# Dividing attention by its sums without transposes: the key sums of each head broadcast by matmuls with half-ones weights

## The chip, the cores and the metric

One core of a Trainium2 chip runs the whole program: TensorE (PE), VectorE (DVE), ScalarE (ACT), GpSimd (POOL) and the queues that issue DMAs. The metric is the device time of one execution in microseconds; the kernel before has three such runs, and one of them was profiled. A profile taken on this core names, for each instruction, its start, its length and what released it.

## The reference, cut to what matters

Sixteen sequences of 128 tokens, width 256, pass two layers: single-head cross attention, a slot-routing stage, then a 16-head cross attention with a two-matmul feed-forward, and last a mixture of eight experts. The change touches the 16-head attention alone. Per sequence it is:

```
q = x @ Wq + bq ; k = y @ Wk + bk ; v = y @ Wv + bv      # 128 x 256 each, 16 heads of 16
p[h] = softmax(q[h] @ k[h].T / 4)                        # 128 queries x 128 keys, per head
out  = concat_h(p[h] @ v[h])                             # 128 x 256
y2   = relu(out @ W1 + b1) @ W2 + b2
```

## The kernel before, in words

The sequences are worked in four groups of four (`GB = 4`). The steps of the 16-head attention of group n and the steps of the first layer for group n+1 are written into each other by hand, one list of calls per engine, in a hardware loop of `LAST` = 3 rounds; a fourth, shorter copy does the last group's attention alone (calls with `LAST`). Every engine runs its list in order, and counting semaphores tie the lists together: `s["ot"]`, say, counts finished divisions.

The attention of a group has eight **units**: unit u is sequence `bb = u // 2` and half `t = u % 2` of the heads, so eight heads. For each unit:

- POOL `spread_keys`, PE `score1` (scores of eight heads into two PSUM banks), DVE `shift` (maximum, then subtraction, lines 1120 and 1124), ACT `exp1` (L485), PE `turn_probs1` (eight transposes, L624), ACT `probs1_turned` (copy to `PQ`, L491), PE `attend1`.
- `attend1` (L620 is the line in the helper `mm` where each matmul is issued) multiplies, for each of eight heads, a weight block of 128 keys x 32 columns with the 128 x 128 probabilities. Columns 0 to 15 of the block are the head's values, 16 to 31 hold ones, so the 32 output rows are the head's 16 outputs and, 16 times, the sum of its exponentials. The output goes to 32 of the 128 PSUM rows (`32 * st`), so that four heads lie above each other, and the other four stand beside them (`at`). A float32 matmul is two passes on PE, each with its own weight load.
- DVE `divide`, once per sequence (two units): a transpose of the 128 x 512 output into `by_query` (L1128; blocks of 32 x 32), a reciprocal of the 16 sums (L1131), two multiplications (L1134), and a transpose back into `OT` (L1137).

`attend_bank` picks the PSUM bank that `attend1` writes and `divide` reads. In the loop a sequence's two units share a bank, and the first of them waits (`s["oq"]`) until DVE has read the sequence before. In the last group banks 2 and 7 alternate. After the last unit PE goes on with `hidden1` (rows with `OT,keep`), which waits for `s["ot"]`. ACT `value1` copies the value projection from PSUM into `V1`, between the ones that POOL had set at the start.

In the loop, DVE's list around the division is: shift 0, shift 1, maximum of the first layer, shift 2, `over_sum`, shift 3, `add_attention`, divide 0, `gather_stats`, shift 4, `norm`, shift 5, divide 1, shift 6, shift 7, `top`, divide 2, divide 3.

## Time and profile before

| what | value |
|---|---|
| runs of the kernel | 708.56, 709.32, 713.72 us; median 709.32 |
| the profiled execution | 708.56 us, of which 706.7 us are the span from first to last instruction |
| mean granted TensorE clock | 0.927 of full speed |
| the three rounds of the loop, from one start of the transposes of `XH3` to the next | 83.54, 181.23, 278.56 and 375.90 us |
| last group's attention, to the start of its `hidden1` | 375.90 to 418.53 us |
| experts, from the first gathered rows | 475.69 us to the end |

[...]

### The profile page before, as it was taken

What the parts mean: (1) busy time and instruction counts of PE and PEld (TensorE: products, weight loads), DVE (VectorE), ACT (ScalarE), POOL (GpSimd) and SP (SyncE); (2) the same over time, 40 slices, a digit from 0 to 9 for tenths busy, and PEclk for the clock granted to TensorE, in tenths of its full rate; (3) what the DMA queues carried; (4) which work ended last, traced back from release to release, by engine and by line L of the source; (5) the groups of instructions that cost most, each with busy time, mean ns of one, the idle gap of its engine ahead of it and who ended that gap; (6) DMA issues with size and microseconds to landing.
All of it is one profiled execution on the core that took longest, in us unless ns stands there. A gap on an engine that the chain in (4) does not pass through costs nothing.

```text
span 706.7 us, 10616 instructions
## 1 busy us (share of the span) xinstructions
PE 577.2 (82%) x3774; PEld 459.2 (65%) x3775; DVE 324.8 (46%) x821; ACT 220.7 (31%) x357; POOL 180.9 (26%) x151
## 2 busy tenths in 40 slices
PE   4968587789887898778997686219999999999993
PEld 3837445477554486444774445219999999999992
DVE  4344656756737738567463877561111111111110
ACT  1232045541354531456413531002222222222220
POOL 2100131200422002321002300043445444444422
PEclk9997899999998999998999998558999999999997
DMA  9900100000300001100001000265888888888831
GB/s 345 370 0 23 59 1 0 1 24 1 119 0 0 0 22 62 57 0 0 0 0 59 1 1 1 63 246 173 226 248 246 242 232 233 251 245 230 233 83 22
DMA packets 26376, 72.79 MB, mean 103 GB/s; under 512 B 4496, under 2 KB 18064, under 8 KB 21104
## 3 DMA queue, kind: packets, MB, share of 16 engines
q1 hardware_dynamic: 14352, 57.64, 23.0%
q0 software_dynamic: 7488, 10.39, 9.0%
q10 hardware_dynamic: 4512, 4.46, 1.9%
q8 instruction: 13, 0.21, 0.1%
q14 instruction: 11, 0.09, 0.0%
HBM read 62.84 MB, written 9.64 MB: 103 GB/s over the span
## 4 chain that ended last, share of the span: by engine, by line
PE 65%; issue 11%; DVE 9%; ACT 7%; DVEq 3%; POOL 3%; DMA 1%; POOLq 0%; ACTq 0%
PE ps L620 48%; PE ps L963 9%; PE ps L624 7%; ACT ring L485 2%; POOL var_xh L312 2%; DVE mx L1120 1%; DVE ring L1124 1%; ACT ring L491 1%; DVEq L1033 1%; POOL ring L369 1%; DVE XH L1001 1%; DVE arena L1032 1%; ACT arena L412 1%; ACT arena L442 1%; ACT L485 1%
## 5 line engine op out<-in xcount | busy, mean ns | idle before, releaser
L620 PE MATMUL ps<-keep,arena 128*128 128x128 f32 (+2 forms) x1344 | 165.6, 281 | 0.8 <-ACT arena L437 0.8
L620 PEld LDWEIGHTS ps<-keep,arena 128*128 128x128 f32 x1344 | 159.5, 193 | 6.4 <-ACT arena L437 4.6
L1393 DVE TENSOR_TENSOR keep<-keep,ps 128x512 f32<-128x512 f32 x39 | 26.9, 689 | 175.1 <-PE ps L620 175.1
L383 POOL DMA_INDIRECT out_x<-OT,row_no x39 | 61.7, 1583 | 113.9 <-ACT OT L598 90.4
L312 POOL TENSOR_TENSOR var_xh<-var_xh,minus_half 128x4 f32<-128x4 f32 x16 | 16.9, 1058 | 240.0 <-DVE var_xh L996 240.0
L620 PE MATMUL ps<-arena,keep 128*128 128x256 f32 (+1 forms) x184 | 71.0, 538 | 5.9 <-DVE arena L1060 2.8
L963 PE MATMUL ps<-w2e,keep 128*128 x312 | 73.6, 379 | 0.0
L1120 DVE TENSOR_REDUCE mx<-ps 128x8 f32<-128x1024 f32 x32 | 39.0, 1217 | 56.3 <-PE ps L620 56.3
L963 PEld LDWEIGHTS ps<-w2e,keep 128*128 128x128 f32 x312 | 56.4, 190 | 6.1
L587 ACT COPY keep<-ps 128x256 f32<-128x256 f32 x39 | 14.6, 373 | 146.4 <-PE ps L624 146.4
L624 PEld LDWEIGHTS ps<-keep,ring 128*128 128x128 f32 x256 | 30.2, 149 | 43.1 <-ACT ring L485 39.5
L325 POOL TENSOR_TENSOR ring<-arena,keep 128x512 f32<-128x512 f32 x32 | 33.2, 1040 | 93.8 <-PE ps L620 93.8
L620 PEld LDWEIGHTS ps<-arena,keep 128*128 128x128 f32 x184 | 38.1, 214 | 28.2 <-issue 19.1
L624 PE MATMUL ps<-keep,ring 128*128 128x128 f32 x256 | 37.4, 293 | 22.6 <-ACT ring L485 22.6
L620 PE MATMUL ps<-ring,arena 64*128 64x512 f32 x128 | 39.6, 699 | 15.3 <-DVE ring L1124 12.2
L491 ACT COPY ring<-ps 128x1024 f32<-128x1024 f32 x32 | 32.4, 1012 | 55.6 <-PE ps L624 55.6
L375 POOL DMA_INDIRECT keep<-normed,row_no x39 | 38.6, 991 | 15.0 <-issue 11.3
L1124 DVE TENSOR_TENSOR ring<-ps,mx 128x1024 f32<-128x1024 f32 x32 | 39.2, 1225 | 2.4
L485 ACT ACTIVATE ring<-ring 128x1024 f32<-128x1024 f32 x32 | 34.1, 1065 | 14.6 <-DVE ring L1124 14.5
L620 PE MATMUL ps<-arena 128*128 128x128 f32 (+2 forms) x192 | 33.4, 327 | 5.7 <-DVE arena L1104 3.1
L620 PEld LDWEIGHTS ps<-arena 128*128 128x128 f32 x192 | 28.1, 203 | 13.8 <-DVE arena L1104 4.7
L591 ACT ACTIVATE keep<-ps 128x512 f32<-128x512 f32 x39 | 23.3, 598 | 41.1 <-PE ps L620 41.1
(201 smaller groups left out, 738.3 us busy)
## 6 DMA issues: line engine op xcount, KB each, us to landing
arena<-in_w SPq DMA_DIRECT2D x39, 1024.0 KB, 5.4
w2e<-in_w SPq DMA_DIRECT2D x8, 512.0 KB, 22.8
keep<-in_keep SPq DMA_DIRECT2D x1, 3075.0 KB, 18.9
ring<-in_fold SPq DMA_DIRECT2D x1, 2112.0 KB, 10.7
arena<-in_x SPq DMA_DIRECT2D x4, 512.0 KB, 3.4
arena<-in_ctxT SPq DMA_DIRECT2D x4, 512.0 KB, 3.8
out_x<-X ACTq DMA_DIRECT2D x4, 512.0 KB, 3.1
normed<-XH ACTq DMA_DIRECT2D x4, 512.0 KB, 4.0
```

Of the source, the lines that this page charges most:

```text
L312: pool.tensor_tensor(var[name][:, :], var[name][:, :], minus_half[:, :], ALU.pow).then_inc(s["rs_" + name], 1)
L325: pool.tensor_tensor(KB[u % 2], KT[:, t, bb * S:(bb + 1) * S].unsqueeze(1).broadcast_to([P, HT4, S]), kept("head_mask").unsqueeze(2).broad ...
L375: pool.indirect_dma_start(out=XI[t % DEEP], out_offset=None, in_=xh_d, in_offset=bass.IndirectOffsetOnAxis(ap=row_no[:, t:t + 1], axis=0)) ...
L383: pool.indirect_dma_start(out=out_d, out_offset=bass.IndirectOffsetOnAxis(ap=row_no[:, t:t + 1], axis=0), in_=YO[t % DEEP], in_offset=None ...
L485: act.activation(PP[u % 2], PP[u % 2], ACT.Exp, scale=float(HD) ** -0.5).then_inc(s["exp"], 1)
L491: act.copy(PQ[u % 2], ps[:, 5:7, :].rearrange("p t (h n) -> p (t h) n", h=4)).then_inc(s["pt"], 1)
L620: ins = pe.matmul(out, w, m, start=(k == 0), stop=(k == len(pairs) - 1))
L624: return pe.transpose(out, t, ident)
L963: ins = pe.matmul(Y_PS[r % 2], HA[r % 2][:, k * P:(k + 1) * P], w2e[:, bass.ds(at + k * D, D)], start=(k == 0), stop=(k == INTER // P - 1))
L1120: dve.tensor_reduce(mx[u % 2][:, :], sc, AXX, ALU.max)
L1124: dve.tensor_tensor(PP[u % 2], sc, mx[u % 2][:, :].unsqueeze(2).broadcast_to([P, HT8, S]), ALU.subtract).then_inc(s["sub"], 1)
L1393: dve.tensor_tensor(HA[r % 2], HA[r % 2], ps[:, 2 * (r % 2) + 1, :], ALU.mult).then_inc(act_ok, 1)
```

## The change

The output of `attend1` no longer carries the sums in rows that must be transposed. Heads are paired: `V1` now holds for each pair two blocks of 32 columns, the even head's values in columns 0 to 15 with zeros in 16 to 31, and the odd head's the other way. Two matmuls that accumulate in PSUM give 32 rows with both heads' outputs, in the order that `OT` wants. Two more, with the constant `ones_half` (ones in 16 of 32 columns) as weights, give the sums in the same rows, beside them. So each unit has 16 matmuls in place of 8. DVE's `divide` now runs per unit, eight times a group: a reciprocal of 128 x 128 sums from PSUM and one multiplication from PSUM straight into `OT`. The bank is 7 for units 0 to 6, in the last group too, and each of units 1 to 6 waits for the division of the unit before (`s["ot"]`); unit 7 uses bank 0. POOL sets `V1` to zeros in place of ones; ACT's `value1` is two copies of half the columns; the first constant transfer is 64 columns longer.

```diff
-            def attend1(n, u, last=False):
+            def attend1(n, u):
                 bb, t = u // 2, u % 2
                 pe.wait_ge(s["pt"], UNITS * n + u + 1)
-                if not t and bb and attend_bank(bb, last) == attend_bank(bb - 1, last):
-                    pe.wait_ge(s["oq"], GB * n + bb)
-                if not t and last and bb >= 2:
-                    pe.wait_ge(s["oq"], GB * n + bb - 1)
-                for o in range(2):
-                    for st in range(4):
-                        at = (2 * t + o) * S
-                        ins = mm(ps[32 * st:32 * st + 32, attend_bank(bb, last), at:at + S], [(VS[:, bb, HT8 * t + 2 * st + o, :], PQ[u % 2][:, 2 * st + o, :])])
+                if 0 < u < UNITS - 1:
+                    pe.wait_ge(s["ot"], UNITS * n + u)
+                for st in range(4):
+                    out = ps[32 * st:32 * st + 32, attend_bank(u), :]
+                    mm(out[:, 0:S], [(V1[:, bb, o, 32 * (4 * t + st):32 * (4 * t + st) + 32], PQ[u % 2][:, 2 * st + o, :]) for o in range(2)])
+                    ins = mm(out[:, S:2 * S], [(kept("ones_half", 2)[:, o, :], PQ[u % 2][:, 2 * st + o, :]) for o in range(2)])
                 ins.then_inc(s["ot_ps"], 1)
-            def divide(n, b, last=False):
-                dve.wait_ge(s["ot_ps"], UNITS * n + 2 * b + 2)
-                dve.transpose(by_query[:, :], bank(attend_bank(b, last))).then_inc(s["oq"], 1)
-                settle()
-                q = by_query.rearrange("p (t o k n) -> p t o k n", t=KD, o=2, k=4)
-                dve.reciprocal(head_sum.rearrange("p (t o k) -> p t o k", t=KD, o=2), q[:, :, :, :, HD])
-                settle()
-                for t in range(KD):
-                    dve.tensor_tensor(heads_out[:, t * P:(t + 1) * P].rearrange("p (k o n) -> p o k n", k=4, o=2), q[:, t, :, :, 0:HD],
-                                      head_sum[:, t * HT8:(t + 1) * HT8].rearrange("p (o k) -> p o k", o=2).unsqueeze(3).broadcast_to([P, 2, 4, HD]), ALU.mult)
-                settle()
-                dve.transpose(OT[:, :, b * S:(b + 1) * S], split(heads_out[:, :], KD)).then_inc(s["ot"], 1)
+            def divide(n, u):
+                bb, t = u // 2, u % 2
+                dve.wait_ge(s["ot_ps"], UNITS * n + u + 1)
+                o = attend_bank(u)
+                dve.reciprocal(rc[u % 2][:, :], bank(o)[:, S:2 * S])
+                settle()
+                dve.tensor_tensor(OT[:, t, bb * S:(bb + 1) * S], bank(o)[:, 0:S], rc[u % 2][:, :], ALU.mult).then_inc(s["ot"], 1)
...
             def value1(n):
                 act.wait_ge(s["v1_ps"], n + 1)
-                act.copy(VS[:, :, :, 0:HD], halves(5).rearrange("p t (h n) -> p t h n", n=HD)).then_inc(s["v1"], 1)
+                for o in range(2):
+                    half = lambda v: v.rearrange("p t (h n) -> p t h n", n=32)[:, :, :, o * HD:(o + 1) * HD]
+                    ins = act.copy(half(V1[:, :, o, :]), half(halves(5)))
+                ins.then_inc(s["v1"], 1)
```

DVE's list changes with it. In the loop the order is now: shift 2, divide 0, `over_sum`, shift 3, `add_attention`, divide 1, `gather_stats`, shift 4, `norm`, divide 2, shift 5, divide 3, shift 6, divide 4, shift 7, `top`, divide 5, 6, 7. In the last group it is shift u, then divide u-2.

On PE, in the loop, unit 1's part before; `ps<-ring,V 32x128` is one attend matmul and `L624` the transposes of unit 2 ahead of it:

```order
L624 MATMUL ps<-keep,ring 128x128 [waits s_pt,s_exp]
L624 MATMUL ps<-keep,ring 128x128 x7
L620 MATMUL ps<-ring,V 32x128 [waits s_pt]
L620 MATMUL ps<-ring,V 32x128 x7
L751 REGISTER_ALU
L620 MATMUL ps<-ring,arena 128x512 [waits s_sub,s_kb]
L620 MATMUL ps<-ring,arena 128x512
```

And now, where `ps<-ring,keep 32x128` is a matmul with `ones_half`:

```order
L622 MATMUL ps<-keep,ring 128x128 [waits s_pt,s_exp]
L622 MATMUL ps<-keep,ring 128x128 x7
L618 MATMUL ps<-ring,V 32x128 [waits s_ot,s_pt]
L618 MATMUL ps<-ring,V 32x128
L618 MATMUL ps<-ring,keep 32x128 x2
L618 MATMUL ps<-ring,V 32x128 x2
L618 MATMUL ps<-ring,keep 32x128 x2
L618 MATMUL ps<-ring,V 32x128 x2
L618 MATMUL ps<-ring,keep 32x128 x2
L618 MATMUL ps<-ring,V 32x128 x2
L618 MATMUL ps<-ring,keep 32x128 x2
L749 REGISTER_ALU
```

The unit has a second wait, s_ot, and its 16 matmuls stand grouped by the 32 output rows that they write: four for the first 32 rows, four for the next. Before, each matmul wrote other rows than the one ahead of it.

On DVE, in the loop, from a division to the register step that opens shift 5, before:

```order
L1128 STREAM_TRANSPOSE by_query<-ps 128x512 [waits s_ot_ps]
L1131 RECIPROCAL head_sum<-by_query 128x16
L1134 TENSOR_TENSOR heads_out<-by_query,head_sum 128x2x4x16 x2
L1137 STREAM_TRANSPOSE OT<-heads_out 128x2x128
L994 BN_AGGR mv_xh<-stat_xh 128x2 x4
L996 TENSOR_SCALAR var_xh<-mv_xh 128x4
L1119 REGISTER_ALU
L1120 TENSOR_REDUCE mx<-ps 128x8 [waits s_sc_ps]
L1124 TENSOR_TENSOR ring<-ps,mx 128x1024 [waits s_pt_ps]
L1001 TENSOR_SCALAR arena<-arena,mv_xh,var_xh 128x256 [waits s_rs_xh2]
L1001 TENSOR_SCALAR arena<-arena,mv_xh,var_xh 128x256 x3
L1119 REGISTER_ALU
```

And now:

```order
L1126 RECIPROCAL rc<-ps 128x128 [waits s_ot_ps]
L1128 TENSOR_TENSOR OT<-ps,rc 128x128
L990 BN_AGGR mv_xh<-stat_xh 128x2 x4
L992 TENSOR_SCALAR var_xh<-mv_xh 128x4
L1115 REGISTER_ALU
L1116 TENSOR_REDUCE mx<-ps 128x8 [waits s_sc_ps]
L1120 TENSOR_TENSOR ring<-ps,mx 128x1024 [waits s_pt_ps]
L997 TENSOR_SCALAR arena<-arena,mv_xh,var_xh 128x256 [waits s_rs_xh2]
L997 TENSOR_SCALAR arena<-arena,mv_xh,var_xh 128x256 x3
L1126 RECIPROCAL rc<-ps 128x128 [waits s_ot_ps]
L1128 TENSOR_TENSOR OT<-ps,rc 128x128
L1115 REGISTER_ALU
```

The transposes are gone, the reciprocal reads 128 x 128 from PSUM, and another division stands between `norm` (L1001 before, L997 now) and shift 5.

## Rows read from the trace of the kernel before

**Rows 1.** The page, part 1.
```profile
PE 577.2 (82%) x3774; PEld 459.2 (65%) x3775; DVE 324.8 (46%) x821; ACT 220.7 (31%) x357; POOL 180.9 (26%) x151
```

**Rows 2.** The page, the chain that ended last, by engine.
```profile
PE 65%; issue 11%; DVE 9%; ACT 7%; DVEq 3%; POOL 3%; DMA 1%; POOLq 0%; ACTq 0%
```

**Rows 3.** Windows of PE, L620 alone: length, busy (passes running or starting), clock, DMA.
```profile
208.76:208.80 0.04, 0.03 (x4) 1.00 0.00 0
...
208.89:208.94 0.05, 0.05 (x8) 1.00 0.00 0
...
209.11:209.16 0.05, 0.05 (x12) 1.00 0.00 0
```

**Rows 4.** Chain, expert stage: full-width passes of 128 columns.
```profile
483.91 3.57 PE ps L620 x32
```

**Rows 5.** L751, PE's sequencer (durations, first and last start).
```profile
L751 PEldq ALU_OP  x1: 32/32/32, 202.5 to 202.5; - x1
```

**Rows 6.** Window of PE from that instant to the score's start.
```profile
202.51:205.60 3.09, 3.09 (x19) 1.00 0.00 0
```

**Rows 7.** Groups on DVE by shape: a shift's second step, the division, norm, a long reciprocal.
```profile
L1124 DVE TENSOR_TENSOR ring<-ps,mx 128x1024 f32<-128x1024 f32 x32 | 39.2, 1225 | 2.4
...
L1128 DVE STREAM_TRANSPOSE by_query<-ps 128x512 f32<-128x512 f32 x16 | 11.4, 711 | 9.8 <-PE ps L620 9.7
L1001 DVE TENSOR_SCALAR arena<-arena,mv_xh,var_xh 128x256 f32<-128x256 f32 x32 | 11.0, 407 | 5.7 <-POOL var_xh L312 5.7
...
L1134 DVE TENSOR_TENSOR heads_out<-by_query,head_sum 128x128 f32<-128x128 f32 x32 | 8.4, 304 | 1.2
L1137 DVE STREAM_TRANSPOSE OT<-heads_out 128x256 f32<-128x256 f32 x16 | 7.1, 445 | 1.2
L1066 DVE RECIPROCAL arena<-arena 128x256 f32<-128x256 f32 x4 | 7.0, 1753 | 0.3
...
L1131 DVE RECIPROCAL head_sum<-by_query 128x16 f32<-128x16 f32 x16 | 4.1, 254 | 1.4
```

**Rows 8.** Timeline of PE, second round of the loop: start, length, releaser.
```profile
208.77 0.64 PE L620 MATMUL ps<-ring,V 128*32 128x128 f32 x16
209.34 0.66 PE L624 MATMUL ps<-keep,arena 128*128 128x128 f32 x4
...
222.22 2.08 PE L620 MATMUL ps<-ring,arena 64*128 64x512 f32 x4 [4.06 <-DVE ring L1124]
...
239.90 1.09 PE L624 MATMUL ps<-keep,ring 128*128 128x128 f32 x8 [1.49 <-ACT ring L485]
...
242.11 0.65 PE L620 MATMUL ps<-ring,V 128*32 128x128 f32 x16 [0.55 <-ACT ring L491]
242.68 7.21 PE L620 MATMUL ps<-OT,keep 128*128 128x384 f32 x32
```

**Rows 9.** Timeline of DVE, the same round.
```profile
211.11 1.22 DVE L1120 TENSOR_REDUCE mx<-ps 128x8 f32<-128x1024 f32 x1 [1.70 <-PE ps L620]
...
216.76 0.70 DVE L1128 STREAM_TRANSPOSE by_query<-ps 128x512 f32<-128x512 f32 x1
...
218.98 0.38 DVE L994 BATCH_NORM_AGGREGATE mv_xh<-stat_xh 128x2 f32<-128x6 f32 x4
...
219.54 1.22 DVE L1120 TENSOR_REDUCE mx<-ps 128x8 f32<-128x1024 f32 x1
...
230.86 1.18 DVE L1120 TENSOR_REDUCE mx<-ps 128x8 f32<-128x1024 f32 x1
```

**Rows 10.** Windows after the gap, rounds 1, 2, 3: each engine's busy time, then the clock.
```profile
125.80:132.20 6.40, 6.29 (x40) 3.63 (x40) 4.60 (x8) 3.52 (x5) 3.00 (x2) 0.73 0.01 3
...
222.20:228.60 6.40, 6.38 (x36) 4.37 (x36) 3.60 (x6) 2.63 (x4) 3.00 (x2) 0.52 0.00 0
...
319.20:325.60 6.40, 6.36 (x40) 4.23 (x40) 4.08 (x7) 3.05 (x5) 3.00 (x2) 0.63 0.00 0
```

**Rows 11.** Timeline of PE, the last group's end.
```profile
418.53 7.21 PE L620 MATMUL ps<-OT,keep 128*128 128x384 f32 x32
```

More of the change, by code:

```diff
@@ L168, in build @@
         mx = [sb(f"mx{n}", [P, HT8]) for n in range(2)]
-        by_query = sb("by_query", [P, 2 * D])
-        head_sum = sb("head_sum", [P, NH])
-        heads_out = sb("heads_out", [P, D])
+        rc = [sb(f"rc{n}", [P, P]) for n in range(2)]
         gl = sb("gl", [P, B, NE])
@@ L340, in _ @@
             roots_in(0)
[L341 removed]
+            pool.memset(V1[:, :, :, :], 0.0).then_inc(v1_zero, 1)
             pool.wait_ge(rows_in, 16)
@@ L915, in _ @@
                 if u:
-                    attend1(LAST, u - 1, last=True)
-            attend1(LAST, UNITS - 1, last=True)
+                    attend1(LAST, u - 1)
+            attend1(LAST, UNITS - 1)
             hidden1(LAST)
@@ L1273, in _ @@
                 shift(n, 2)
+                divide(n, 0)
                 over_sum(n + 1)
@@ L1276, in _ @@
                 add_attention(n + 1)
-                divide(n, 0)
+                divide(n, 1)
                 gather_stats("xh2")
@@ L1280, in _ @@
                 norm(n + 1, X0, XH0, D, "xh2")
+                divide(n, 2)
                 shift(n, 5)
-                divide(n, 1)
+                divide(n, 3)
                 shift(n, 6)
+                divide(n, 4)
                 shift(n, 7)
                 top(n + 1)
-                divide(n, 2)
-                divide(n, 3)
+                divide(n, 5)
+                divide(n, 6)
+                divide(n, 7)
                 shares(n + 1)
@@ L1302, in _ @@
                 shift(LAST, u, 0 if u % 2 else 3)
-                if u >= 3 and u % 2:
-                    divide(LAST, u // 2 - 1, last=True)
-            divide(LAST, GB - 1, last=True)
+                if u >= 2:
+                    divide(LAST, u - 2)
+            divide(LAST, UNITS - 2)
+            divide(LAST, UNITS - 1)
             route(0, B - GB)
@@ L1433 @@
     col = lambda w: tiles(w.reshape(-1, 1))[:, :, 0]
+    half = np.zeros((P, 2, 32), np.float32)
+    half[:, 0, :HD] = 1
+    half[:, 1, HD:] = 1
     keep = packed(KEEP, KEEP_N, {
-        "ident": np.eye(P, dtype=np.float32), "ones": np.ones((P, P), np.float32),
+        "ident": np.eye(P, dtype=np.float32), "ones": np.ones((P, P), np.float32), "ones_half": half,
         "head_mask": np.tile(np.kron(np.eye(HT4, dtype=np.float32), np.ones((HD, 1), np.float32)), (2, 1)),
```

18 lines of the change are left out of this document (7 added, 11 removed).

## The prediction

> **What bounds the kernel now.** I read the busy shares first: PE 82%, DVE 46%, ACT 31% [rows 1]. The chain of waits agrees: 65% of it is PE, 9% DVE, 7% ACT [rows 2]. So in most stages a microsecond more on PE is a microsecond more in all, and one less on DVE is worth nothing, except where PE waits for DVE. To find such places I went through PE's timeline in the second round of the loop: the one long gap is 4.06 us before a score at 222.22, released by DVE's shift 4 [rows 8]. On DVE's side this is a stretch without idle time that holds `add_attention`, the first division and shift 4 [rows 9]. The gap has a second price: the score behind it takes 2.08 us, and in the 6.4 us behind it the granted clock is 0.52 (0.73 and 0.63 in the first and third round) [rows 8, 10].
>
> **DVE's part.** An old division is 711 + 254 + 2 x 304 + 445 ns of instructions [rows 7], and from its start at 216.76 to the next instruction at 218.98 it takes 2.22 us [rows 9]; 16 of them. A new one is a reciprocal of 128 elements per row and a multiplication of 128. The trace has reciprocals of 16 (254 ns) and 256 elements (1753 ns) [rows 7]: (1753 - 254) / 240 = 6.25 ns per element, so 254 + 112 x 6.25 = 954 ns. The multiplication has the size of the old ones: 304 ns; a settle between, as between the old ones, some 0.07. Together 1.32 us, and 32 of them: 42.2 in place of 35.5 us, so DVE does about 7 us more. What counts is where. At shift 4, 1.32 stands in place of 2.22: 0.9 saved in the stretch for which PE waits. Divide 0 goes ahead of shift 3, where DVE idles 1.70 us before 211.11 [rows 9]: covered. Divide 2 comes to stand ahead of shift 5, and divides 5, 6, 7 behind `top`.
>
> **PE's part.** A unit has 16 matmuls of two passes, so 32 passes in place of 16. What a pass costs depends on how many run at once. Full-width passes of the same 128 columns: 32 in 3.57 us, 0.112 each [rows 4]. The old unit ran four at a time: 4 passes run in the first window, 8 in the next, since the first four have not ended, then 12 [rows 3]; starts come in bursts of four, one burst per 0.11 to 0.13 us. [...]
>
> [...]
>
> [...]
>
> **The sum, second round.** (1) Unit 0 ends 0.88 later, and so shift 3 starts 0.88 later than 211.11. (2) The divisions save 0.9 before shift 4, so it starts at 219.54 as before, and the score behind it at about 222.1. (3) PE's gap there shrinks, since units 1 and 2 and what was held up before them fill it: from 4.06 to some 1.7 us. A gap of 1.49 us, ahead of 239.90, leaves the eight transposes behind it at 1.09 us, their time at full clock [rows 8], so I take it that the clock doesn't fall. (4) Then score, transposes and the rows' transposes take half as long as in the slow stretch. Shift 5 starts 0.4 later (divide 2 is ahead of it), but shift 6, which before waited for the slow PE until 230.86 [rows 9], starts at 219.54 + 2.5 + 1.4 + 1.3 + 2.5 + 1.3 = 228.5, some 2.3 earlier (a shift is twice 1.22 and a settle; `norm` four times 0.41 less what overlaps, 1.4 [rows 7]). (5) Units 3 to 5 and waits for ACT take back most: the transposes of unit 7 come 0.7 earlier. (6) Unit 6 now waits for divide 5, which follows `top`: it starts 0.5 earlier than before. (7) It and unit 7 (at 242.11 before [rows 8]) each take 0.88 more with nothing beside them, and unit 7's copy no longer sets its start: `hidden1`, at 242.68 before [rows 8], starts at 243.3, **+0.6**. Behind it PE is busy nearly without a break, so that stays.
>
> In the first and third round the slow stretch cost less: 6.4 x (0.73 - 0.52) = 1.3 and 6.4 x (0.63 - 0.52) = 0.7 us less [rows 10]. What the clock gives back is smaller by that: +1.9 and +1.3. The three rounds: **+3.8**.
>
> **The last group** has no other work. DVE sets its pace: shift 2.5 and divide 1.3 are 3.8 a unit, where it was 2.5 + 1.1 on paper and more with its waits. PE's score, transposes (1.09 [rows 8]) and attend stay just below. The wait of unit u for divide u-1 costs nothing there: that division is done while ACT exponentiates. It starts with unit 0, 0.9 later; from shift 3 on little is added, since the old DVE also waited at times; at the end units 6 and 7 come one behind the other. `hidden1` of this group, at 418.53 before [rows 11], comes **1.6** later.
>
> ACT's second copy and the 64 columns more of the constants lie beside longer waits: 0. The sum is 3.8 + 1.6 = +5.4 us on 708.56, the profiled run's own time (706.7 of it the span), or 709.3 + 5.4 = **714.7 us** against the median.
>
> **The rivals.**
> 1. *All four row groups still run at once.* +0.44 a unit. Then `hidden1` starts 0.8 earlier in the second round (the 2 x 0.44 at its end go, and what leads up to it too), in the others 0.5 later and 0.1 earlier, and the last group ends 0.4 later: within 0.5 us of now, **709 us**. For it: nothing in the old unit shows a limit to the look-ahead.
> 2. *The look-ahead frees its places in order*, so the first group holds up the third: 16 steps, +1.32 a unit. The same walk gives +2.5 in the second round, +3.8 and +3.2 in the others, +4.1 in the last: **723 us**, slower than before. It decides the sign as soon as a unit needs over 10 steps or so.
> 3. *No overlap between groups*, 29 steps: PE becomes the bound of every unit. The walk gives +12.8 in the second round, 40.4 in all three, and 15.5 in the last: **765 us**.
> 4. *Faster*: the slow stretches go, and unit cost is at its lower bound, with a reciprocal shorter than 954 ns. Shift 4 would come earlier by that too. At most 2.7 us a round, **701 us**.
>
> That the change doesn't do what it says, that is, that the matmuls don't double, the order of PE's list excludes.
>
> **How the numbers follow.** Forecast (10 to 14 steps) 0.33, rival 1 0.27, rival 2 0.20, rival 3 0.15, rival 4 0.05. A measurement here can tell about 1% (7 us, so 702.2 to 716.4) from no change. Faster: rival 4, 0.05. Slower: rivals 2 and 3 and the upper quarter of the forecast, 0.43. The same: 0.52. The range leaves out rivals 3 and 4, 0.20 in all: from 706 (rival 1 with the reciprocal at its best) to 728 (rival 2 with the clock still falling after the gap, some 1.5 us a round more).
>
> **What the changed profile would show.** The new unit's 32 passes in about 1.5 us (1.1 in rival 1, 2.0 in rival 2, 3.4 in rival 3); the reciprocal of 128 at 0.95; PE's gap before the score behind shift 4 under 2 us and the clock there at 1.00; unit 6 released by DVE's multiplication behind `top`; `hidden1` of the last group about 5.4 us later. I am wrong if the steps of a unit are others, or if the clock falls elsewhere because of new gaps in the last group.

## The result: 4% slower, and the profile after

The changed kernel takes 739.8 us (median of four runs, 737.38 to 744.55) against 710.7 of the kernel before: ratio 1.0414, 95% interval 1.0347 to 1.0483. The forecast was 714.7 us with a range from 706 to 728, so it was wrong. Medians here and below are over all runs of a kernel; the ratios leave out runs over 1.5% above the fastest of their kernel, and only two of the experiments have such runs ("second bank" two of twelve, "divide first" three of twelve). The profiled execution took 736.18 us, its span is 734.3 in place of 706.7: 27.6 us more.

The page after, part 1 (busy time of each engine) and the chain that ended last, by engine. Before these were [rows 1, 2]:

```profile
PE 628.2 (86%) x4286; PEld 514.6 (70%) x4287; DVE 334.3 (46%) x805; ACT 222.0 (30%) x361; POOL 180.9 (25%) x151
...
PE 70%; issue 10%; DVE 8%; ACT 4%; POOL 3%; DVEq 2%; DMA 1%; POOLq 0%; ACTq 0%
```

PE is busy 51 us longer, and its share of the chain is 5 points up. DVE's busy time is 9.5 us up (about 7 were expected) and its share of the chain is down. So the loss is on PE. The groups of part 5 that are new:

```profile
L618 PE MATMUL ps<-ring,V 128*32 128x128 f32 x512 | 64.0, 278 | 1.5 <-DVE OT L1128 1.5
L618 PE MATMUL ps<-ring,keep 128*32 128x128 f32 x512 | 63.5, 273 | 0.0
...
L1126 DVE RECIPROCAL rc<-ps 128x128 f32<-128x128 f32 x32 | 30.6, 955 | 28.9 <-PE ps L618 28.9
```

The two PE rows overlap in time, so their 64.0 and 63.5 us don't add up: a unit lasts 2.39 us (below), and 32 of them 76 us, where 32 x 0.57 = 18 us stood before [rows 8]. PE waits 1.5 us in all for the divisions, so the new wait in front of each unit costs next to nothing. Where the 2.39 us come from shows in PE's timeline of unit 0 in the second round (start, length, tile; `V` is a value pass, `keep` a pass with `ones_half`):

```profile
214.51 0.62 PE L618 MATMUL ps<-ring,V 128*32 128x128 f32 x4
214.97 0.27 PE L618 MATMUL ps<-ring,keep 128*32 128x128 f32 x1
214.97 0.30 PE L618 MATMUL ps<-ring,V 128*32 128x128 f32 x1
215.08 0.27 PE L618 MATMUL ps<-ring,keep 128*32 128x128 f32 x1
215.11 0.27 PE L618 MATMUL ps<-ring,V 128*32 128x128 f32 x1
215.19 0.27 PE L618 MATMUL ps<-ring,keep 128*32 128x128 f32 x1
...
216.26 0.27 PE L618 MATMUL ps<-ring,V 128*32 128x128 f32 x1
216.37 0.60 PE L618 MATMUL ps<-ring,keep 128*32 128x128 f32 x4
216.90 0.33 PE L622 MATMUL ps<-keep,arena 128*128 128x128 f32 x1
```

The program has four V passes and four `keep` passes for the first 32 rows, then the same for the next. The first four run alone. From 214.97 on, the `keep` passes of one row group run beside the V passes of the next. This goes on until 216.26, and at 216.37 the last four `keep` passes are alone again. That is 4 + 4 + 4 + 4 + 4 = **20 steps** of 0.11 to 0.13 us; the unit takes 216.90 - 214.51 = 2.39 us where it took 0.57 [rows 8]. Windows over the same stretch (length, busy, passes running or starting, clock):

```profile
214.45:214.95 0.50, 0.44 (x4) 1.00 0.00 0
214.95:215.43 0.48, 0.48 (x10) 1.00 0.00 0
215.43:215.90 0.47, 0.47 (x12) 1.00 0.00 0
...
216.36:216.88 0.52, 0.52 (x8) 1.00 0.00 0
```

The granted clock is 1.00 all the while. In the old unit 12 passes were under way in a twentieth of a microsecond [rows 3].

To compare kernels without what differs by chance outside, I take from each profile **four stretches**: in each round from the start of unit 0's transposes to the start of `hidden1`, and the same in the last group. Before, they are 33.96, 34.93, 34.53 and 28.34 us; after, 39.63, 39.63, 39.64 and 35.62. That is 22.8 us of the 27.6. Of the other 4.8, 3.0 are one stage of the third round, at 301.57. It took 6.69 us at a granted clock of 0.55, where the same stage took 3.67 us at 1.00 before, at 291.12:

```profile
301.57 6.69 PE L618 MATMUL ps<-arena,qk 128*128 128x512 f32 x8 [1.26 <-ACT arena L402]
```

### The profile page after: what moved, and what is told of

Read it like the earlier page. It is cut to its first block, busy times and chain, and to the rows that moved or that the text cites. A ratio compares the mean times of both kernels' runs of the same rounds, so it can differ in the third digit from the quotient of the medians.

```text
span 734.3 us, 11628 instructions
## 1 busy us (share of the span) xinstructions
PE 628.2 (86%) x4286; PEld 514.6 (70%) x4287; DVE 334.3 (46%) x805; ACT 222.0 (30%) x361; POOL 180.9 (25%) x151
## 4 chain that ended last, share of the span: by engine, by line
PE 70%; issue 10%; DVE 8%; ACT 4%; POOL 3%; DVEq 2%; DMA 1%; POOLq 0%; ACTq 0%
PE ps L618 54%; PE ps L959 9%; PE ps L622 7%; POOL var_xh L307 1%; ACT ring L483 1%; DVE mx L1116 1%; DVEq L1029 1%; DVE ring L1120 1%; POOL ring L364 1%; DVE rc L1126 1%; DVE XH L997 1%; DVE arena L1028 1%; ACT arena L407 1%; ACT L483 1%; DMA arena<-in_x 1%
## 5 line engine op out<-in xcount | busy, mean ns | idle before, releaser
L618 PE MATMUL ps<-ring,V 128*32 128x128 f32 x512 | 64.0, 278 | 1.5 <-DVE OT L1128 1.5
L618 PE MATMUL ps<-ring,keep 128*32 128x128 f32 x512 | 63.5, 273 | 0.0
L618 PEld LDWEIGHTS ps<-ring,keep 128*32 128x32 f32 x512 | 56.0, 110 | 0.0
L618 PEld LDWEIGHTS ps<-ring,V 128*32 128x32 f32 x512 | 45.5, 109 | 6.3 <-issue 6.3
L622 PEld LDWEIGHTS ps<-keep,ring 128*128 128x128 f32 x256 | 28.6, 143 | 26.9 <-ACT ring L483 22.6
L622 PE MATMUL ps<-keep,ring 128*128 128x128 f32 x256 | 35.5, 283 | 9.9 <-ACT ring L483 9.9
L1126 DVE RECIPROCAL rc<-ps 128x128 f32<-128x128 f32 x32 | 30.6, 955 | 28.9 <-PE ps L618 28.9
L618 PE MATMUL ps<-ring,arena 64*128 64x512 f32 x128 | 36.4, 647 | 5.2 <-ACT arena L478 3.2
```

The source lines that it names most:

```text
L618: ins = pe.matmul(out, w, m, start=(k == 0), stop=(k == len(pairs) - 1))
L622: return pe.transpose(out, t, ident)
L1126: dve.reciprocal(rc[u % 2][:, :], bank(o)[:, S:2 * S])
```

## Experiments

A **row group** is here one of the four groups of 32 output rows. The theory at the start: the order of the passes is the whole cause. Rivals: the doubling of the passes in any order; the single bank with its waits; strict program order, in which no pass starts ahead of one that stands before it in the program (29 steps for the changed unit, the count of rival 3). Every kernel was timed against the kernel before on the same chip. "Steps" are counted from the theory that was formed after the first four runs (it stands behind "before, grouped"). The unit runs from its first pass to the next work, at a granted clock of 1.00, and the stretches are those of one profile each.

| kernel | steps | unit, us | three rounds, us | last group | median, us | ratio to before |
|---|---|---|---|---|---|---|
| before | 4 | 0.57 | 33.96 34.93 34.53 | 28.34 | 711 to 714 | |
| changed | 20 | 2.39 | 39.63 39.63 39.64 | 35.62 | 739.80 | 1.0414 (1.0347 to 1.0483) |
| rows inner | 8 | 1.01 | 34.39 34.24 35.51 | 28.06 | 713.95 | 1.0018 (0.9981 to 1.0056) |
| pairs inner | 8 | 1.04 | 34.53 34.54 34.41 | 28.14 | 712.04 | 0.9988 (0.9954 to 1.0021) |
| two by two | 12 | 1.47 | 35.06 35.07 35.07 | 31.25 | 719.27 | 1.0121 (1.0064 to 1.0177) |
| before, grouped | 4 | 0.60 | 33.95 35.01 33.97 | 32.42 | 717.71 | 1.0079 (1.0041 to 1.0116) |
| six, then two | 14 | 1.74 | 36.11 36.10 36.11 | 31.29 | 724.10 | 1.0147 (1.0096 to 1.0198) |
| no sums | 4 | 0.57 | 33.08 32.32 32.79 | 28.87 | 715.12 | 1.0015 (0.9992 to 1.0039) |
| before, twice | 8 | 1.01 | 36.42 35.22 36.18 | 31.37 | 723.50 | 1.0144 (1.0099 to 1.0189) |
| before, twice, grouped | 20 | 2.39 | 42.00 40.35 40.34 | 35.74 | 741.46 | 1.0409 (1.0335 to 1.0484) |
| shift earlier | 8 | 1.01 | 33.56 33.55 33.55 | 29.99 | 716.83 | 1.0048 (1.0022 to 1.0075) |
| second bank | 8 | 1.01 | 33.68 33.67 33.67 | 28.06 | 708.44 | 0.9951 (0.9914 to 0.9987) |
| divide first | 8 | 1.01 | 32.95 32.95 32.96 | 28.07 | 706.64 | 0.9934 (0.9900 to 0.9968) |
| before, reordered | 4 | 0.58 | 34.56 34.74 35.84 | 28.58 | 718.12 | 1.0083 (1.0047 to 1.0120) |

### The order alone

**Rows inner.** The same 16 matmuls, the row groups innermost:

```diff
-                for st in range(4):
-                    out = ps[32 * st:32 * st + 32, attend_bank(u), :]
-                    mm(out[:, 0:S], [(V1[...], PQ[...]) for o in range(2)])
-                    ins = mm(out[:, S:2 * S], [(kept("ones_half", 2)[:, o, :], PQ[...]) for o in range(2)])
+                for kind in range(2):
+                    for o in range(2):
+                        for st in range(4):
+                            lhs = kept("ones_half", 2)[:, o, :] if kind else V1[...]
+                            ins = pe.matmul(ps[32 * st:32 * st + 32, attend_bank(u), kind * S:(kind + 1) * S], lhs, PQ[...], start=(o == 0), stop=(o == 1))
```

> The changed kernel with the same 16 matmuls of an attend unit in another order: V for the even heads on row groups 0, 1, 2, 3, then V for the odd heads on 0 to 3, then ones_half likewise, so that neighbouring matmuls write different rows. [...] Rival 1 (doubling): the 32 passes cost 2.4 us a unit in any order; time 735 to 743. Rival 2 (strict program order): 17 steps, 2.06 us a unit, time about 728. Rival 3 (coupling): what costs is the one PSUM bank and the wait of each unit for the division of the unit before; then a gap released by the division stands before most attend units and the time stays above 725.

Its timeline of unit 1 in the second round, and the score behind shift 4:

```profile
216.31 0.64 PE L778 MATMUL ps<-ring,V 128*32 128x128 f32 x16
216.77 0.62 PE L778 MATMUL ps<-ring,keep 128*32 128x128 f32 x16
217.32 1.13 PE L618 MATMUL ps<-ring,arena 64*128 64x512 f32 x4
...
223.89 2.08 PE L618 MATMUL ps<-ring,arena 64*128 64x512 f32 x4 [2.10 <-DVE ring L1121]
```

32 passes in 1.01 us. The order alone takes back 22.3 of the 22.8 us in the stretches and brings the time to 713.95, as before. The time expected (697 to 712) was too low. Three causes of the loss are ruled out: a price of 32 passes that no order changes, the strict order (2.06 us a unit), and the one bank with its waits.

**Pairs inner.** As above, but `o` inside `st`, so four passes per row group:

```diff
                 for kind in range(2):
-                    for o in range(2):
-                        for st in range(4):
+                    for st in range(4):
+                        for o in range(2):
```

> The changed kernel with the V matmuls of all four row groups first (both halves of a pair one behind the other, so four passes per row group), then the ones_half matmuls likewise. Theory (order, four waiting places): 11 steps, 1.37 us a unit, 8 to 11 us slower than the version with the row groups innermost. With eight waiting places it would be 9 steps (1.15 us), with two 18 (2.17 us); strict program order 25 steps (2.97 us, slower than now). Doubling: 2.4 us as now.

The unit takes 1.04 us, not 1.37: 8 steps. Four passes one behind the other on the same rows cost next to nothing (0.03 us a unit). **This refutes four waiting places in all**, with which the count of 20 had come out right.

**Two by two.** Row groups 0 and 1 take turns for all their passes, then 2 and 3:

```diff
+                for two in range(2):
                 for kind in range(2):
                     for o in range(2):
-                        for st in range(4):
+                        for st in (2 * two, 2 * two + 1):
```

> [...]
1.47 us, 12 steps, not 14. A whole unit in its timeline:

```profile
215.43 0.63 PE L779 MATMUL ps<-ring,V 128*32 128x128 f32 x8
215.89 0.28 PE L779 MATMUL ps<-ring,keep 128*32 128x128 f32 x2
215.90 0.30 PE L779 MATMUL ps<-ring,V 128*32 128x128 f32 x2
216.00 0.28 PE L779 MATMUL ps<-ring,keep 128*32 128x128 f32 x2
...
216.36 0.61 PE L779 MATMUL ps<-ring,keep 128*32 128x128 f32 x8
216.90 0.70 PE L618 MATMUL ps<-ring,arena 64*128 64x512 f32 x2
```

Row groups 2 and 3 start (215.90) just as row groups 0 and 1 start their fifth passes (215.89). In the changed kernel it was the same: 214.97 for both.

**Before, grouped.** The old eight matmuls, both of a row group together:

```diff
-                for o in range(2):
-                    for st in range(4):
+                for st in range(4):
+                    for o in range(2):
                         at = (2 * t + o) * S
```

> The kernel before with only the order of its own eight matmuls of a unit changed: both of a row group one behind the other, so four passes per group; nothing is added. Theory (order, four waiting places): 7 steps in place of 4, 0.91 us in place of 0.57 a unit, time 5 to 11 us above the kernel before: 715 to 721. Strict program order: 13 steps, 1.6 us a unit, 735 or more. Doubling or coupling: no difference, 709 to 711.

```profile
216.77 0.66 PE L620 MATMUL ps<-ring,V 128*32 128x128 f32 x16
217.36 0.70 PE L620 MATMUL ps<-ring,arena 64*128 64x512 f32 x2
```

0.59 us: still four steps. The time went up by 0.8% all the same, but not in the units, which explain about 32 x 0.02 = 0.7 us; that 717.71 lies in the 715 to 721 expected is luck. The edit itself adds no step. In the profile the last group has 32.42 us in place of 28.34, since the clock was low in it: the transposes of units 0, 1, 4 and 7 and the score of unit 2 ran at a granted clock of 0.50 (transposes in 1.76 to 1.97 us, the score in 2.08, where those at 1.00 took 1.09 and 1.13). The mean clock of this kernel's runs is 0.908 to 0.919, that of the kernel before 0.912 to 0.927. Why the clock falls more often here stays open.

**The theory after four runs:** each group of 32 output rows holds four passes, one running and three waiting. A fifth pass for the same rows stands at the door, and behind it the whole program. It gives 4 steps for the old unit in either order, 8 for pairs inner, for groups of eight 3 x 4 + 8 = 20 (each group starts four steps behind the one ahead), and for two by two 4 + 8 = 12. All of these were known when it was formed, so it needed a new case.

**Six, then two.** Three matmuls (six passes) per row group, then the fourth of each. By the theory a row group starts two steps behind the one ahead, the last at step 6. Its six passes end at 12, two more follow: 14.

```diff
-                for kind in range(2):
-                    for o in range(2):
-                        for st in range(4):
+                for part in ((0, 1, 2), (3,)):
+                    for st in range(4):
+                        for k in part:
+                            kind, o = k // 2, k % 2
```

> The changed kernel with the order of a unit's 16 matmuls changed to three per row group (V even, V odd, ones_half even: six passes), row group after row group, and then the fourth (ones_half odd) of each: two passes per row group. The first four runs showed 8 steps for the version with groups of four passes (unit 1.04 us), where four waiting places in all would have given 11. Theory now (places per row group): each row group holds four passes, one running and three waiting; a fifth for the same rows stands at the door and holds up all that is behind it in the program. Counted: 14 steps, 14 x 0.114 + 0.12 = 1.71 us a unit (the version now 20 steps, 2.39; two by two 12 steps, 1.47 measured). With three places per row group 17 steps (2.06 us), with five 11 (1.37 us), with eight waiting places in all 11 to 12. Rival: only runs of eight passes are slow for another reason (the switch between V and ones_half weights); then 8 to 9 steps, 1.05 to 1.15 us. Time about 722 us by the theory.

```profile
219.44 0.66 PE L779 MATMUL ps<-ring,V 128*32 128x128 f32 x6
219.90 0.27 PE L779 MATMUL ps<-ring,keep 128*32 128x128 f32 x1
...
220.57 0.68 PE L779 MATMUL ps<-ring,keep 128*32 128x128 f32 x8
221.18 0.70 PE L618 MATMUL ps<-ring,arena 64*128 64x512 f32 x2
```

1.74 us against 1.71 expected; three places would have made 2.06, five 1.37. The first row says it too: six V passes start before the first `keep`, four of row group 0 and two of row group 1. The rival (only runs of eight passes are slow, for another reason) said 1.05 to 1.15 us and falls. The time, 724.1 (two runs), is near the 722 expected. Whether the chip counts passes or instructions (the page of the changed kernel counts 4286 passes and 4287 weight loads, so four passes are some eight instructions) was not tried, nor whether the places go with the output rows or with something else that differs between the row groups, nor passes of another length or type.

### The two halves of the change apart

**No sums**: DVE's new division with PE's old amount of work.

```diff
-                for kind in range(2):
+                for kind in range(1):
...
-                dve.reciprocal(rc[u % 2][:, :], bank(o)[:, S:2 * S])
+                dve.reciprocal(rc[u % 2][:, :], ones)
```

> DVE's part of the change alone: the changed kernel with the row groups innermost, without the eight ones_half matmuls, so a unit has 16 passes as before; the reciprocal reads a constant tile of ones in place of the sums, so the output is not divided by the sums. All the rest of DVE's new division stands (two instructions per unit, one bank, the waits). Theory (DVE's part gains what PE's doubling costs): unit 0.57 us, PE's gap ahead of the score behind shift 4 about 2 us in place of 4.06, time 700 to 706 us, 1 to 2% under the kernel before on the same chip. Rival (the division's part is worth nothing, other work hides it): 711 to 714 us, as before.

PE's gaps in the second round:

```profile
219.37 0.65 PE L778 MATMUL ps<-ring,V 128*32 128x128 f32 x16 [0.74 <-DVE OT L1129]
222.55 1.13 PE L618 MATMUL ps<-ring,arena 64*128 64x512 f32 x4 [2.54 <-DVE ring L1121]
...
227.50 1.13 PE L618 MATMUL ps<-ring,arena 64*128 64x512 f32 x4 [1.35 <-DVE ring L1121]
```

The gap of 4.06 us [rows 8] isn't gone, it is split: 0.74 + 2.54 + 1.35 = 4.63 us. DVE saved 0.9 us ahead of shift 4 and got divide 2 (1.3 us) ahead of shift 5. What it gains is that the scores behind the pieces take 1.13 us, but for one of 1.47 us in the first round, where the score behind the old gap took 2.01 to 2.08: the three stretches lose 5.2 us (103.4 to 98.2). In the whole time the gain doesn't show (ratio 1.0015, where 700 to 706 us were expected): 3 us more lie behind the last `hidden1`, where the experts may get other rows since the attention isn't divided, and the rest in stages between the stretches. How much of that belongs to the division stays open.

**Before, twice**: PE's doubling with the old division, the row groups innermost. Each attend matmul is issued twice.

```diff
-                for o in range(2):
+                for o in (0, 0, 1, 1):
                     for st in range(4):
```

> PE's part of the change alone, in the good order: the kernel before with each round of four attend matmuls (one per row group) issued twice, the second writing the same values again, so 32 passes a unit with the row groups innermost; DVE's division is the old one. Theory (places per row group): 8 steps, 1.03 us a unit, +0.44 us for each of 32 units, of which some is hidden in the gap of 4.06 us ahead of the score behind shift 4: 5 to 12 us above the kernel before. Rival (PE has room for the 32 passes): no difference.

Unit 1.01 us, time 9.5 us above the kernel before: the doubling costs what eight steps cost. The last group alone pays 3.0 of the 7.4 us in the stretches, part of it at a granted clock of 0.50 (the attend unit at 418.61 took 1.94 us there, where one at 1.00 took 1.08). Against this run "rows inner" tells what the new division is worth when PE has the 32 passes anyway: 7.0 us in the stretches (139.2 to 132.2), and about 9 us in the time (ratios 1.0144 and 1.0018). So in a good order the new division pays for the doubled passes, and no more.

**Before, twice, grouped**: the same, in the changed kernel's order.

```diff
-                for o in (0, 0, 1, 1):
-                    for st in range(4):
+                for st in range(4):
+                    for o in (0, 0, 1, 1):
```

> PE's part of the change alone, in the changed kernel's order: the kernel before with every attend matmul issued twice (the second writes the same values again), grouped by row group, so eight passes on the same 32 rows one behind the other, as in the changed kernel; DVE's division and the bank waits are the old ones. Theory (places per row group, order the whole cause): 20 steps, 2.39 us a unit as in the changed kernel; the stretches and the time as there or a little longer, since the DVE part gave 0 to 5 us: 738 to 748 us. Rival (the changed kernel's new waits and its one bank have a part in the loss): 725 to 732 us.

```profile
223.24 2.46 PE L620 MATMUL ps<-ring,V 128*32 128x128 f32 x32
225.63 1.13 PE L620 MATMUL ps<-ring,arena 64*128 64x512 f32 x4
```

2.39 us a unit and 741.46 us (two runs): the whole loss, without any of the new waits, the new bank or the new division. This kernel has no `ones_half` and accumulates nothing over two matmuls, so neither the change of weights nor the accumulation is the cause. The bad order costs 18 us more than a good one (741.46 to 723.50).

### Looking for a version that beats both

**Shift earlier.** With rows inner, PE still waited 1.18 us (for ScalarE's copy) and 2.10 us (for shift 4) in the second round, while DVE had no idle time from 213.6 to 228.7. So what can wait was moved behind shift 5:

```diff
                 shift(n, 3)
-                add_attention(n + 1)
+                add_attention(n + 1, (0,))
                 divide(n, 1)
-                gather_stats("xh2")
                 shift(n, 4)
-                norm(n + 1, X0, XH0, D, "xh2")
+                add_attention(n + 1, (1,))
+                gather_stats("xh2")
                 divide(n, 2)
                 shift(n, 5)
+                norm(n + 1, X0, XH0, D, "xh2")
```

> The changed kernel with the row groups innermost and DVE's list in the loop reordered: shift 3, first half of add_attention, divide 1, shift 4, second half, statistics, divide 2, shift 5, and only then norm; on PE the transposes of norm's result move behind score 6, and ScalarE's copy of them behind the exponentials of unit 5. Nothing is added or left out. Theory (in this stretch DVE is the bound, from 216.0 to 228.7 us without idle time, and what can wait must go behind shift 5): attend 2 loses its 1.2 us gap, score 6 starts some 1.4 us earlier, and the stretches of half clock behind the gap shrink; 1.5 to 2.5 us a round, time 705 to 709 us where the version with the row groups innermost has 713.95. Rival (the gaps only move, behind the wait of turn_x2, hidden or top): within 2 us of 713.95.

```profile
221.55 1.13 PE L618 MATMUL ps<-ring,arena 64*128 64x512 f32 x4 [1.00 <-DVE ring L1121]
...
225.08 0.65 PE L778 MATMUL ps<-ring,V 128*32 128x128 f32 x16 [1.38 <-DVE OT L1129]
...
227.51 1.13 PE L618 MATMUL ps<-ring,arena 64*128 64x512 f32 x4 [1.35 <-DVE ring L1121]
```

The gaps moved and shrank a little: 3.5 us less in the three stretches than rows inner (100.7 against 104.1). The time didn't follow: 716.83, slower than before. In this profile stages outside the stretches, whose code is the same, took 2.8 us more than with rows inner, and the last group 1.9 us more. Over all profiles but that without sums the span less the four stretches lies between 574.9 and 583.0 us; the profile of the kernel before, the fastest of its first three runs, is the one with 574.9. A gain of 3 us can hide in that. The pieces that were looked at come from the clock (6.69 us at 0.55 in place of 3.67 at 1.00, above); whether all of it does was not shown.

**Second bank.** Unit 3 of each round writes bank 1, which `add_attention` has read by then, and divide 2 goes behind `norm`:

```diff
-            return 7 if u < UNITS - 1 else 0
+            return 1 if u == 3 and not last else 7 if u < UNITS - 1 else 0
...
+                if u == 3 and not last:
+                    pe.wait_ge(s["var_xh2"], n + 2)
```

> The reordered version (row groups innermost, shift 4 and shift 5 earlier, norm behind shift 5) with one thing more: unit 3 of each round writes bank 1, free by then, in place of 7, so it waits for the statistics (bank 1 read by add_attention) and not for divide 2; divide 2 moves behind norm, and unit 4 waits for divide 2, hidden for divide 3. Theory (what is left of PE's gaps in this stretch comes from the one bank: 1.38 us ahead of unit 3): the stretch from the transposes of unit 0 to hidden1, 33.55 us in each round of the reordered version, 34.0 to 34.9 in the kernel before and 39.63 in the changed one, comes to about 32.5; the time 3 us under the reordered version's 716.83, so about 714. Rival: DVE is the bound there, and the gap moves behind shift 6; stretch 33.2 to 33.6, no difference in time.

The stretch stayed (33.67 where "shift earlier" had 33.55), as the rival had it: PE now waited for `norm` instead.

```profile
226.67 1.09 PE L622 MATMUL ps<-keep,arena 128*128 128x128 f32 x8 [1.50 <-DVE arena L1003]
```

Yet the time was 708.44, 0.5% under the kernel before. Against "shift earlier" the last group (28.06, there 29.99) and the stages between (5.2 us less) account for it; their code is the same, so no run shows it to be a gain of the second bank. Why PE waited shows on DVE, where `norm` took 2.81 us:

```profile
223.81 2.81 DVE L1003 TENSOR_SCALAR arena<-arena,mv_xh,var_xh 128x256 f32<-128x256 f32 x4
```

The view by source line of the same four (shortest, median and longest in ns, first and last start):

```profile
L1003 DVE TENSOR_SCALAR arena<-arena,mv_xh,var_xh x4: 401/402/1837, 223.8 to 226.2; 128x256 f32<-128x256 f32 x4
```

Three of its instructions took 0.40 us and one 1.84. On POOL an addition ran meanwhile:

```profile
223.50 2.00 POOL L329 TENSOR_TENSOR X<-X,rows 128x1024 f32<-128x1024 f32 x1
```

**Divide first.** Divide 2 back ahead of `norm`, so that `norm` starts when POOL is nearly done; on PE and ScalarE unit 5's part goes ahead of the first layer's:

```diff
                 shift(n, 5)
-                norm(n + 1, X0, XH0, D, "xh2")
                 divide(n, 2)
+                norm(n + 1, X0, XH0, D, "xh2")
...
-                turn_x2(n + 1)
                 turn_probs1(n, 5)
+                turn_x2(n + 1)
                 attend1(n, 4)
```

> The version with the second bank, with divide 2 ahead of norm on DVE, and the transposes of unit 5 ahead of turn_x2 on PE (ScalarE's copies likewise). In the version with the second bank the first of norm's four instructions took 1.84 us where the others took 0.40; POOL's addition to X0 ran beside it, from 223.50 to 225.50, and PE waited 1.50 us for norm. Theory (that instruction was held up by POOL's): moved behind divide 2 it starts at about 225.1, norm takes 1.6 to 2.0 us in place of 2.81, and the stretch to hidden1 is 32.7 to 33.3 in place of 33.67. Rival: DVE's load up to shift 6 is what counts, stretch 33.5 or more. Time 705 to 709, by the granted clock's chance; the kernel before was 712.4 to 714 in its runs.

```profile
227.69 1.57 DVE L1003 TENSOR_SCALAR arena<-arena,mv_xh,var_xh 128x256 f32<-128x256 f32 x4
```

And on PE, the transposes that wait for it:

```profile
229.31 1.10 PE L622 MATMUL ps<-keep,arena 128*128 128x128 f32 x8 [0.47 <-DVE arena L1003]
```

`norm` takes 1.57 us (1.6 to 2.0 expected), the gap for it 0.47 in place of 1.50, and the stretch is 32.95, as expected. **706.64 us, ratio 0.9934 (0.9900 to 0.9968)**: this version beats the kernel before by 0.7% and the changed one by more than 4%. The 0.7% is small: with the three slowest of the twelve runs, 714.1 to 714.2 us, counted in, the means are 0.5% apart. Its stretches are 4.8 us shorter than before (126.9 against 131.8), about the 4.5 us between the medians; its mean clock is higher too (0.926 to 0.945, before 0.916 to 0.927). PE's gaps are shorter, which may be the reason; no run shows it.

**Before, reordered.** Would the new lists have done that without the new division? (On PE and ScalarE the lists change as in "divide first".)

```diff
-                add_attention(n + 1)
+                add_attention(n + 1, (0,))
                 divide(n, 0)
-                gather_stats("xh2")
                 shift(n, 4)
-                norm(n + 1, X0, XH0, D, "xh2")
+                add_attention(n + 1, (1,))
+                gather_stats("xh2")
                 shift(n, 5)
                 divide(n, 1)
+                norm(n + 1, X0, XH0, D, "xh2")
```

> The kernel before, with its own attend matmuls, its own division and its own banks, and only the lists reordered as in the improved version: first half of add_attention, divide 0, shift 4, second half, statistics, shift 5, divide 1, norm; on PE turn_x2 behind the transposes of unit 5, ScalarE's copies likewise. Theory (the gain of the improved version over the kernel before comes from this order, not from the division without transposes, since doubling PE's passes costs what the shorter division gives): the gap of 4.06 us ahead of score 5 goes to 2.0 to 2.5, the stretch from 34.5 to 31.5 to 33, time 1 to 1.5% under the kernel before: 702 to 707 us. Rival (the division without transposes is what pays once its order of passes is right): stretch 34 or more, time within 0.5% of the kernel before.

```profile
222.65 1.13 PE L620 MATMUL ps<-ring,arena 64*128 64x512 f32 x4 [2.46 <-DVE ring L1124]
...
227.42 1.38 PE L620 MATMUL ps<-ring,arena 64*128 64x512 f32 x4 [2.04 <-DVE ring L1124]
```

No: the gap is only split (2.46 + 2.04), the four stretches sum to 133.7 us (131.8 before), and the time is 718.12, 0.8% above the kernel before. My theory on this run was wrong, and the rival's "within 0.5%" was missed too. So the gain doesn't come from the lists alone. Nor do the lists alone gain with the new division ("shift earlier"); "divide first" has the second bank besides, and which part gives how much was not taken apart.

## Why the prediction was wrong

**The step that failed** is the look-ahead in "PE's part": "With a look-ahead of 16 passes, refilled as passes start, two groups run at first, three from the second step, the fourth from the fifth step: 12 steps." The 16 was read from PE's sequencer [rows 5, 6]. It is true of the sequencer: it had done the register step of a score 16 passes early. But how far ahead the sequencer was did not tell how far passes start out of order. The limit that fits the measured units is four passes per row group (4, 8, 12, 14 and 20 steps in 0.57, 1.01, 1.47, 1.74 and 2.39 us), and the unit took 20 steps and 2.39 us where 12 steps and about 1.5 us were forecast. The old unit couldn't show it, since its four row groups took turns and none ever had more than two passes one behind the other [rows 3]. So the evidence in hand bounded the limit from below only. The prediction said as much in rival 1 ("nothing in the old unit shows a limit"), but then filled in the sequencer's number. Between 8 and 29 steps there was no row to choose by, and the range should have reached up to at least half of the way from 12 to 29 steps.

**The sizes once the steps are right** held in sum, in part by luck. The version with two by two has just 12 steps, and the forecast for 12 was +5.4 us: measured 719.27 against 713.06, +6.2, and +4.7 in the stretches. But the parts differ: +1.8 in the three rounds (+3.8 forecast) and +2.9 in the last group (+1.6 forecast). The unit took 1.47 us (about 1.5 forecast, from 0.57 [rows 8] and 0.88), the gap ahead of the score behind shift 4 was 1.64 us (some 1.7 forecast), and that score ran at a granted clock of 1.00 (1.13 us), as forecast:

```profile
219.86 0.63 PE L779 MATMUL ps<-ring,V 128*32 128x128 f32 x8 [0.80 <-DVE OT L1130]
223.04 1.13 PE L618 MATMUL ps<-ring,arena 64*128 64x512 f32 x4 [1.64 <-DVE ring L1122]
```

The 0.80 us ahead of unit 2, a wait of the one bank for a division, stood in no term of the sum. Rival 1, with 8 steps, said within 0.5 us of before: rows inner has ratio 1.0018, pairs inner 0.9988. What the forecast lacked was the number 20: a straight line between its 723 us for 16 steps and its 765 us for 29 gives 736 us for 20, an estimate, where 739.8 was measured. The terms of the sum that measured otherwise are PE's: 1.82 us a unit in place of 0.88; +15.5 us in place of +3.8 in the three rounds, and in the last group +7.3 in place of +1.6.

**The last group.** The forecast had DVE set the pace at 3.8 us a unit, PE just below. With the row groups innermost that is so: units start 3.66 apart, at 406.82, 410.48 and 414.14, and DVE has no idle time. With 20 steps PE has a score, transposes and an attend unit, 1.06 + 1.02 + 2.39 = 4.47 us of work a unit and becomes the bound, without a gap:

```profile
415.49 0.62 PE L618 MATMUL ps<-ring,V 128*32 128x128 f32 x4
...
417.88 1.13 PE L618 MATMUL ps<-ring,arena 64*128 64x512 f32 x4
418.94 1.09 PE L622 MATMUL ps<-keep,ring 128*128 128x128 f32 x8
419.96 0.62 PE L618 MATMUL ps<-ring,V 128*32 128x128 f32 x4
```

**DVE's own times** were right: the reciprocal of 128 elements takes 955 ns where 954 were worked out from lengths 16 and 256 [rows 7], and a division from 230.00 to 231.23 is 1.23 us (1.32 forecast). "Shift 4 starts as before" was not: it starts 11.76 us behind unit 0's first pass, where it was 10.77 [rows 8, 9], since unit 0 ends later and DVE waits for it. **The gap** ahead of the score behind shift 4 shrank below 2 us (0.67) and the granted clock stayed at 1.00, as forecast, though because PE was late (unit 2 ended at about 228.3) and not because DVE was early:

```profile
228.94 1.13 PE L618 MATMUL ps<-ring,arena 64*128 64x512 f32 x4 [0.67 <-DVE ring L1120]
```

The window behind it, each engine's busy time and then the clock:

```profile
228.90:235.30 6.40, 6.36 (x56) 4.56 (x56) 5.60 (x9) 4.04 (x5) 3.00 (x2) 1.00 0.00 0
```

In the kernel before the clock there was 0.52 [rows 10]. **Unit 6** is released by DVE's multiplication behind `top`, as forecast, at the price of 0.48 us:

```profile
248.88 0.60 PE L618 MATMUL ps<-ring,V 128*32 128x128 f32 x4 [0.48 <-DVE OT L1128]
```

**Strict program order** gives the 29 steps of rival 3, so 3.4 us a unit and 765 us. The rows above differ: at 214.97 a V pass of row group 1 starts together with the fifth pass of row group 0, ahead of three more of that group that stand before it in the program. So here passes of different row groups did start out of program order; within a row group the trace shows no start out of order (the `keep` passes follow the V passes). How much side by side is worth shows in rows inner, with 32 passes in 1.01 us. The changed kernel has the same passes on the same row groups and needs 2.39.

## What to carry to other kernels

When small matmuls go to different row groups of the output, put the row group in the innermost loop, or at least let no more than two float32 matmuls (four passes) for the same rows stand one behind the other; here that took another order of three loops and was worth 26 us (739.80 to 713.95; a unit 1.01 us, or 1.04 with four passes one behind the other, in place of 2.39). Measured were float32 passes of 128 columns alone. For these an order can be judged by counting steps: four places per row group, in program order. Before taking a limit from a trace, ask whether the trace ever came near it: a look-ahead that was never exhausted gives only a lower bound, and the range must reach to the next case that isn't excluded.

## What the runs showed of the hardware

- **Four passes per row group.** Steps counted with this limit and unit times measured: 4 (0.57 to 0.60 us), 8 (1.01 to 1.04), 12 (1.47), 14 (1.74), 20 (2.39). A line of 0.114 us a step plus 0.12 goes through all of them within 0.03 us (an estimate fitted to these units; all are float32 passes of 128 columns).
- **One pass per row group and step.** In the changed unit at 214.51 the passes of row groups 1 and 2, told apart by their order in the program, start 0.10 to 0.14 us after the one ahead of them on the same rows. Each lasts 0.27 to 0.30 us, so their records overlap: the prediction's "can't run together" holds for their starts alone.
- **A DVE instruction took longer beside an addition on POOL.** In "second bank" `norm`'s first instruction at 223.81 took 1.84 us where the other three took 0.40, and ended 0.15 us after POOL's addition (223.50 to 225.50); it was the same in the other two rounds (1.84 us each). Moved to 227.69 in "divide first", it took 0.60, again ending 0.15 us after POOL's addition (226.14 to 228.14). Not every DVE instruction took longer beside it: the reciprocal at 226.46 took 0.95 us, the mean of the 32. POOL's addition had started first each time. Why `norm` took longer, no run shows.
- **Differences outside the change.** The stages outside the four stretches, with nearly the same code, took between 574.9 and 583.0 us in sum in thirteen profiles. One piece of it is the clock's: the projection at 301.57 took 6.69 us at a granted clock of 0.55, in place of 3.67 at 1.00. For the rest the cause was not looked for.
